# The last additions of a two-layer kernel: one operand in PSUM, and another split between VectorE and GpSimd

**Trace summary.** The page is one execution under the profiler, slowest core; times in us unless marked ns, Lnnn a source line. Parts: engine busy times, 40 slices in busy tenths (PEclk is TensorE's granted clock), DMA queues, the critical chain, the costliest instruction groups (busy, mean ns, idle before and its releaser), DMA issues.

```text
span 1123.7 us, 18904 instructions
## 1 busy us (share of the span) xinstructions
PE 956.6 (85%) x6603; PEld 613.1 (55%) x6610; DVE 847.8 (75%) x1722; ACT 673.8 (60%) x1152; POOL 288.6 (26%) x306
## 2 busy tenths in 40 slices
PE   5788999997377478497999999999999999999990
PEld 4677888886132255362444554555555555555660
DVE  4778889888699688586887687787878879684237
ACT  5555555664388687204665667666767677676423
POOL 4115454546323155151000110111102011020204
PEclk9899999999599689856998999999999999999995
DMA  8435333331011014521222212212122122110004
GB/s 275 127 100 173 120 112 104 108 102 34 19 38 28 28 42 138 161 69 31 73 61 52 62 45 71 56 52 69 53 55 68 47 62 65 43 36 2 1 6 149
DMA packets 76441, 82.52 MB, mean 73 GB/s; under 512 B 41152, under 2 KB 55360, under 8 KB 76352
## 3 DMA queue, kind: packets, MB, share of 16 engines
q1 hardware_dynamic: 75936, 81.23, 24.7%
q10 hardware_dynamic: 416, 0.13, 0.0%
HBM read 54.34 MB, written 26.48 MB: 72 GB/s over the span
## 4 chain that ended last, share of the span: by engine, by line
PE 45%; DVE 7%; ACT 2%; issue 1%; DMA 0%; POOL 0%; POOLq 0%; ACTq 0%; DVEq 0%
PE banks L1853 13%; PE banks L1875 10%; PE banks L1896 10%; PE banks L1884 3%; DVE heads_minus_max L1648 3%; PE banks L1943 2%; PE banks L1863 2%; ACT heads_prob L1532 2%; PE banks L1918 1%; PE banks L1912 1%; DVE xwo L1754 1%; PE banks L1907 1%; DVE heads_stats L1682 1%; DVE heads_max_parts L1659 1%; DMA heads_values<-v_scratch 0%
## 5 line engine op out<-in xcount | busy, mean ns | idle before, releaser
L1648 DVE TENSOR_REDUCE heads_minus_max<-banks 128x1 f32<-128x512 f32 x512 | 340.4, 687 | 116.3 <-PE banks L1884 111.1
L1532 ACT ACTIVATE heads_prob<-banks 128x512 f32<-128x512 f32 x512 | 296.1, 597 | 185.9 <-PE banks L1875 180.7
L1896 PE MATMUL banks<-heads_prob,heads_values 128*32 128x512 f32 x1024 | 140.1, 620 | 0.0
L1884 PE MATMUL banks<-k_stack,q_stack 48*128 48x512 f32 x256 | 113.8, 472 | 10.1 <-DMA heads_values<-v_scratch 9.7
L1884 PE MATMUL banks<-heads_k_stack,heads_q_stack 48*128 48x512 f32 x256 | 111.7, 461 | 8.6 <-DVE heads_minus_max L1648 8.5
L1875 PE MATMUL banks<-q_stack,k_stack 50*128 50x512 f32 x256 | 108.1, 446 | 1.7 <-ACT heads_prob L1532 1.6
L1875 PE MATMUL banks<-heads_q_stack,heads_k_stack 50*128 50x512 f32 x256 | 103.4, 435 | 5.3 <-ACT heads_prob L1532 4.7
L1794 POOL TENSOR_TENSOR heads_gate_i<-heads_gate_i,heads_gate_g 128x1024 f32<-128x1024 f32 x7 | 16.8, 2404 | 263.1 <-ACT heads_gate_g L1563 263.1
L1875 PEld LDWEIGHTS banks<-q_stack,k_stack 50*128 50x128 f32 x256 | 45.9, 189 | 64.5 <-ACT heads_prob L1532 43.8
L1875 PEld LDWEIGHTS banks<-heads_q_stack,heads_k_stack 50*128 50x128 f32 x256 | 45.6, 186 | 58.2 <-ACT heads_prob L1532 48.8
L1853 PE MATMUL banks<-heads_x_parts,weights 64*128 64x512 f32 x504 | 76.1, 403 | 0.4 <-ACT heads_gate_i L1563 0.4
(11 more groups left out here) (293 smaller groups left out, 1981.9 us busy)
## 6 DMA issues: line engine op xcount, KB each, us to landing
mask_in<-in_mask SPq DMA_DIRECT2D x8, 1024.0 KB, 5.6
k_scratch<-attend_k SPq DMA_DIRECT2D x64, 128.0 KB
q_scratch<-h SPq DMA_DIRECT2D x32, 256.0 KB
v_scratch<-attend_v SPq DMA_DIRECT2D x32, 168.0 KB, 6.2
heads_values<-v_scratch SPq DMA_DIRECT2D x32, 168.0 KB
ctx_in<-in_ctxT SPq DMA_DIRECT2D x8, 512.0 KB, 6.5
x<-in_x SPq DMA_DIRECT2D x8, 512.0 KB, 6.5
k_stack<-k_scratch SPq DMA_DIRECT2D x32, 128.0 KB
```

Source lines behind the costliest of these rows:

```text
L1532: nc.scalar.activation(prob[:, kc % 2, head, :], s2[st % 2], ACT.Exp, scale=0.25).then_inc(s["exp_done"], 1)
L1648: nc.vector.tensor_reduce(minus_max[:, tile, head:head + 1], s1[st % 2], AX_X, ALU.max, negate=True).then_inc(s["max_done"], 1)
L1884: nc.tensor.matmul(s1[st % 2], q_st[g][at, slot, tile * P:(tile + 1) * P], k_st[g][at, slot, :], start=True, stop=True).then_inc(s["s1_ful ...
L1896: last = nc.tensor.matmul(out_bank[32 * j:32 * j + 32, :], values[:, g, kc, VW * j:VW * j + 32], prob[:, kc % 2, j, :], start=(kc == 0), s ...
```

**Starting point.**

| What | Value |
|---|---|
| Time, median of 3 runs | 1121.62 us (1119.75 to 1126.72) |
| Time of the profiled execution | 1125.6 us |
| Its span | 1123.7 us |
| TensorE / VectorE / ScalarE / GpSimd busy | 85% / 75% / 60% / 26% |
| First of the sums (L1754) begins | 1097.85 us |
| Eight sums (L1754), busy, mean | 15.8 us, 2,020 ns |
| Four additions on VectorE (L1759), busy, mean | 4.9 us, 1,214 ns |
| Four additions on GpSimd (L1814), busy, mean | 12.2 us, 3,060 ns |

**Computes.**

```python
c0 = jnp.broadcast_to(in_c, (batch, in_c.shape[0]))
def step(c, xt):                       # xt: one of the 8 batches, 512 x 256
    ft = jax.nn.sigmoid(xt @ wf.T + c @ uf.T + bf)
    it = jax.nn.sigmoid(xt @ wi.T + c @ ui.T + bi)
    gt = jnp.tanh(xt @ wc.T + c @ uc.T + bc)
    c = ft * c + it * gt
    return (c, None)
c_final, _ = lax.scan(step, c0, x)
h = jnp.tanh(jnp.einsum('tbi,oi->tbo', x, wo) + c_final @ uo.T + bo)
...
x = x + _L1_ffn_ref(_layernorm(x, axis=-1), ...)
```

**Patch.** The bias is added to the state's product where that product lies, so that `cuo` is banks 2 and 3 of PSUM. The tanh of batches 3, 5 and 7 is written to PSUM (banks 4 and 5, 6 and 7, 0 and 1), and VectorE adds `x` to it from there. The other five batches (0, 1, 2, 4, 6) are added by GpSimd, in SBUF. VectorE makes the sums 0 to 5, the addition of batch 3, the sums 6 and 7, and the additions of 5 and 7.

```diff
-    by_pool = lambda b: b % 2 == 1
-    cuo, bo2_row = attn, xn[:, 0, :]
+    on_dve = (3, 5, 7)
+    by_pool = lambda b: b not in on_dve
+    own_count = lambda b: len([k for k in range(b + 1) if by_pool(k) == by_pool(b)])
+
+    in_tiles = lambda pair: pair.rearrange("p n (t d) -> p (n t) d", d=D)
+    cuo, bo2_row = in_tiles(m["pairs"][1]), xn[:, 0, :]
+    tanh_to = {b: in_tiles(m["pairs"][n]) for b, n in zip(on_dve, (2, 3, 0))}
...
             for b in range(B):
-                sp.wait_ge(s["odd_done" if by_pool(b) else "even_done"], b // 2 + 1)
+                sp.wait_ge(s["pool_added" if by_pool(b) else "dve_added"], own_count(b))
...
                 act.wait_ge(s["sum_done"], b + 1)
-                nc.scalar.activation(xwo[:, of_batch(b), :], xwo[:, of_batch(b), :], ACT.Tanh).then_inc(s["tanh_done"], 1)
+                nc.scalar.activation(tanh_to.get(b, xwo[:, of_batch(b), :]), xwo[:, of_batch(b), :], ACT.Tanh)\
+                    .then_inc(s["tanh_done"], 1)
...
-                last = nc.vector.tensor_tensor(cuo[:, t, :], tail_banks["U"][t // 2][:, t % 2 * D:(t % 2 + 1) * D],
-                                               bo2_row, ALU.add)
+                last = nc.vector.tensor_tensor(cuo[:, t, :], cuo[:, t, :], bo2_row, ALU.add)
...
-            def even(b):
+            def add_rows(b):
                 dve.wait_ge(s["tanh_done"], b + 1)
-                nc.vector.tensor_tensor(xwo[:, of_batch(b), :], x[:, of_batch(b), :], xwo[:, of_batch(b), :], ALU.add)\
-                    .then_inc(s["even_done"], 1)
+                nc.vector.tensor_tensor(xwo[:, of_batch(b), :], x[:, of_batch(b), :], tanh_to[b], ALU.add)\
+                    .then_inc(s["dve_added"], 1)
 
             for b in range(B):
                 total(b)
-                if b >= 2 and not by_pool(b - 2):
-                    even(b - 2)
-            for b in range(B - 2, B):
-                if not by_pool(b):
-                    even(b)
+                if b == 5:
+                    add_rows(3)
+            add_rows(5)
+            add_rows(7)
```

More of the change, by code:

```diff
@@ L1436, in heads @@
              "tail_hi", "tail_lo", "last_state_lo", "last_H_taken", "bo2_in", "cuo_done", "sum_done", "tanh_done",
-             "even_done", "odd_done", "result_out")
+             "dve_added", "pool_added", "result_out")
     s = {k: sem(f"heads_{k}") for k in names}
@@ L1814, in _ @@
                     nc.gpsimd.tensor_tensor(xwo[:, of_batch(b), :], x[:, of_batch(b), :], xwo[:, of_batch(b), :], ALU.add)\
-                        .then_inc(s["odd_done"], 1)
+                        .then_inc(s["pool_added"], 1)
         @block.tensor
```

**Predicted.** GpSimd was to set the end: five additions of 2.34 us from near 1100.2 to 1111.9, 8.5 us earlier, then stores to between 1115.2 and 1117.6. Gain about 7 us; predicted 1115 us, range 1111 to 1120.5.

**After the run.** The kernel now needs 0.55% less time.

The changed kernel takes 1115.76 us (median of 20 runs, 1110.58 to 1121.08), the kernel before 1121.24 us (20 runs, 1116.18 to 1126.99): a ratio of 0.9945, with a 95% interval of 0.9926 to 0.9963. So it is 0.55% faster, about 6 us.

A forecast was written before the change was run, and what follows sets the result against it.

The forecast's parts named there:

- hold each other up: Last 26 us: VectorE and GpSimd, both operands in SBUF, delay each other about 2.2 us in each of three rounds.
- An operation with a PSUM operand costs no more: VectorE's eleven operations in the last stage: 1.17 us each with one PSUM operand, 12.9 us together, ending at 1110.8.
- GpSimd's fifth addition is paid out of time in which it waited: Last stage: five GpSimd additions of 2.34 us, back to back from near 1100.2, end at 1111.9, 8.5 us earlier.
- The end of the stores: After the last additions: batches 6 and 7 become ready together, their stores putting the end between 1115.2 and 1117.6.
- The way to the other side: Last stage: PSUM doesn't part the engines, GpSimd additions stay 3.30 us, last ends near 1121.4; about 1123 us, no separate chance.
- within 1%: Whole kernel: time changes by at most 1% either way, chance 0.93; faster by over 1% 0.05, slower 0.02.

The follow-up runs named there:

- the kernel with the earliest start: Changed kernel with the state's rows and every tanh put back in SBUF, new split and order kept: 1120.86 us, ratio 0.9998.

**Why the prediction was right.**

It forecast 1115 us, and 1115.76 was measured; the way and the mechanism held, and one term was too small. The forecast gain was about 7 us and the timed one 5.5; that the two times lie within 0.8 us says little, because single executions scatter by more than 10 us. Below, a sum is VectorE's addition of the state's product to a batch, an addition is that of the residual `x`, and the stretch is the time from the start of the first sum to the end of the span: 25.85 us before, 20.56 us after.

- **Main cause.** VectorE's operations with both operands in SBUF and GpSimd's additions exclude each other; with one of VectorE's operands in PSUM they run side by side. A sum fell from 2,020 to 1,213 ns, a GpSimd addition from 3,060 to 2,356. With only the place in PSUM, and the old split and order, the kernel took 0.9918 of the time of before (0.9886 to 0.9950) and the stretch 19.4 us; with only the new split and order, all in SBUF, 0.9998 (0.9969 to 1.0026) and 27.2 us, and six sums needed 13.4 us instead of 6.9. With all in SBUF and GpSimd left idle, a sum took 1,218 ns. The prediction's step, that both engines "hold each other up" and that a PSUM operand parts them, is shown by these three.
- **An operation with a PSUM operand costs no more:** right. 1,213 ns, beside 1,218 for the same sum with both in SBUF and GpSimd at rest. The prediction had read it from an operation of half the size.
- **GpSimd's fifth addition is paid out of time in which it waited:** right for the additions. Five of 2.32 us run without a gap, and the last ends 14.0 us behind the first sum's start, where the prediction had 1111.9 - 1097.85 = 14.05, and the kernel before 22.5. But the end gained nothing from the new split: with the place in PSUM and the old split the last addition ended later, at 16.0 us, and the stretch was still 1.2 us shorter (one profile of each): its batch 2 was ready for the store 8.0 us behind the first sum's start and not 9.4, and six stores of 1.5 us follow from there in both.
- **The end of the stores:** the mis-sized term. The prediction had GpSimd set the end, let only the last two batches wait for each other, and put the end 3.3 to 5.7 us behind the last addition; 6.6 us were measured. It read how the last two stores ended before, where the DMA engines rested between the stores, and didn't add up what eight stores of 1.5 us each (512 KB at some 345 GB/s) need when the additions come 8.5 us sooner. GpSimd's third addition ends near 1102.0 (1095.03 + 3 x 2.32), and batch 3, which VectorE had ready at 1100.64, must wait for it because the stores go in order; from there six stores remain, 6 x 1.52 = 9.1 us, which leads to 1111.1; the 2.1 us from there to the end at 1113.2 are left for the first of the six to get under way and the last to land. With stores of half the size (half of the output's rows left out) 3.35 us followed the last addition. So 8.5 us gained in the additions gave 5.3 in the stretch and not the 7 that were forecast; the timed difference, 1121.24 - 1115.76 = 5.5 us, agrees with 5.3.
- **The way to the other side,** that a PSUM operand doesn't part the engines: what it would have cost was seen in the kernel with the new split all in SBUF. That kernel had the last addition 23.3 us behind the first sum's start, where the prediction had set 1121.4 - 1097.85 = 23.55, and a time no better than before.
- **The range and the chances.** The additions' 8.5 us were the most that the prediction's own sum let the change bring, under 1% of the time; so "within 1%" was the right place for nearly all of the chance.

**What to carry to other kernels.**

Where VectorE and GpSimd work at the same time, look in the timeline for operations that last as long as their own time plus the other's: those take turns, and their times add up. Putting one of VectorE's two operands in PSUM, where banks are free, let them run together here at no price that the trace shows (1,213 beside 1,218 ns). Where that can't be done, compare with leaving GpSimd out: here VectorE alone reached 0.9948 of the time of before, and the change 0.9945, though the last stretch, which the scatter ahead of it doesn't reach, was 22.4 us with VectorE alone and 20.6 after the change. When a last stage gets faster, add up the stores behind it from the first batch that is ready: with the data leaving in order, what counts is when the early batches come free, not only when the last one is done. The new split shows this: it ended the additions 2 us sooner (14.0 instead of 16.0 us) but made the stretch 1.2 us longer, by one profile of each.

**What the runs showed of the hardware that was not expected.**

- GpSimd's help was worth less than nothing before: four additions by it and twelve operations by VectorE needed 22.5 us, all sixteen by VectorE 18.25.
- The start of the first sum lay between 1088.12 and 1097.85 us in six profiled executions with the same instructions ahead of it, but for the place where the state's product and bias are left. The latest start came with the lowest mean granted clock of TensorE (0.930) and the three earliest with 0.944 to 0.948; from 450 to 500 us the mean granted clock was 0.68 in the kernel before and 0.70 in the changed one, but 0.80 in the kernel with the earliest start and 0.90 with the halved stores. In the 20 executions of the changed kernel the time and the mean granted clock go against each other as well, with a correlation of -0.67. That the clock makes the difference was not tested. These 9.7 us are nearly twice what the change brings, and they are why the last stretch was compared and not the spans.
- A tanh of 1,024 elements takes 1,028 ns into PSUM and 1,057 into SBUF. The page "ScalarE: Activation LUTs" of the Trainium skill says, in "Step-by-step: what each stage is for", that PSUM is ScalarE's quicker destination; the trace agrees, by 3%.
